# Attention with a guard over the upper levels, stacks through DRAM and score tiles in pairs

### What does this kernel compute?

```python
x = x + attention(layernorm(x))          # x: 2 x 1024 x 128 f32, 16 heads of 8 columns
x = x + mixture(layernorm(x))            # 8 experts of 256 hidden columns, top 2 by softmax gate

# attention: for each query a window of 64 keys, and 4 levels of 8 pooled keys each
As = [S_local] + [q @ Kprev_pooled[l] for l in 1..4]
mn = min over the five of max(A, axis=-1)          # shift of the exponent
exps = [exp(A - mn) for A in As]                   # levels are weighted by 8, 16, 32, 64
out = (exps[0] @ Vwin + sum_l scale[l] * exps[l] @ Vprev_pooled[l]) / esum

# mixture
for e in range(8):
    a, b = split(x @ W1[e].T + b1[e])
    out += ((a * sigmoid(b)) @ Wo.T + bo) * comb[..., e]
```

### Which lines change?

- The guard's shift is now the maximum over the three upper levels alone, in one reduction per step: two steps of four 96-column matmuls per unit in place of four steps of two 256-column ones.
- From unit 1 on the stacks are read back from DRAM: queries, keys and pooled keys of a batch are written there once in three row blocks (high, low, high), and one DMA brings a unit's `qst` or `kst` in place of three; `pkm` is filled by four DMAs directly, and ACT's and DVE's spreading stays for unit 0 alone.
- `vpool` has one buffer per batch, and batch 0's last tiles no longer have to finish before unit 4's first. The end of a unit is two copies into `stage` and two DMAs in place of four copies.
- PE's order takes two score tiles, then value products until at most three tiles are left. `P_RING` goes from 5 to 6.
- The bar is applied by PE for two of eight local tiles in place of four; DVE masks six.
- Of the 52 matmuls of zeros in the start-up 46 stay; the 68 after it go.
- At the start POOL, ACT and DVE share out the clearing of buffers and the split of the weights in another way.

```diff
@@ -145,11 +146,9 @@
 ACT_LAST = {"v", "hidT"}
 ACT_FIRST = {"xT", "qk", "kp", "x2T"}
 LAG = 3
-GUARD_AT = [2, 0, 0, 5, 3, 1, 0]
-
-
-HEADS_AT = {(u, (5 if u == NG - 1 else 6) + j): [(u + 2, j)] for u in range(UNITS - 2) if u + 2 != NG for j in range(GH)}
-HEADS_AT.update({(NG - 1, 0): [(NG, 0), (NG, 1)], (NG - 1, 1): [(NG, 2), (NG, 3)]})
+GUARD_AT = [6, 4, 4, 4, 4, 4, 4]
+
+
...
-    s += [*[("heads", 0, j) for j in range(GH)], ("weight columns",), ("v", 0, 0), *[("guard", 0, m) for m in range(4)], ("shift", 0), ("shiftT", 0)]
-    s += [("v", 0, 1), *[("heads", 1, j) for j in range(GH)]]
+    s += [*[("heads", 0, j) for j in range(GH)], ("weight columns",), ("v", 0, 0), *[("guard", 0, m) for m in range(2)], ("shift", 0), ("shiftT", 0), ("second buffers",)]
+    s += [("v", 0, 1)]
...
     beside = {
-        0: {0: [("pv", 0)], 3: [("stat", 1, 0)], 8: [("stat", 1, 1), ("apply", 1, 0)]},
-        1: {2: [("apply", 1, 1)], 4: [("xT", 1, 0)], 5: [("xT", 1, 1)]},
-        2: {4: [("pool", 1)], 5: [("qk", 1, 0, 0)], 6: [("qk", 1, 0, 1)], 7: [("kp", 1), ("qk", 1, 1, 0), ("qk", 1, 1, 1)]},
+        0: {0: [("pv", 0)], 3: [("stat", 1, 0)], 5: [("stat", 1, 1)], 7: [("apply", 1, 0)], 9: [("apply", 1, 1)]},
+        1: {2: [("xT", 1, 0)], 4: [("xT", 1, 1)], 6: [("pool", 1)], 8: [("qk", 1, 0, 0)], 9: [("qk", 1, 0, 1)]},
+        2: {0: [("kp", 1)], 2: [("qk", 1, 1, 0)], 4: [("qk", 1, 1, 1)], 8: [("pv", 1)]},
         3: {9: [("v", 1, 0)]},
-        4: {0: [("v", 1, 1)], 2: [("norm", NG - 1)], 5: [("rden", 0)], 8: [("spread", 0, 0)],
-            9: [("spread", 0, 1), ("proj", 0, 0), ("proj", 0, 1)]},
-        5: {5: [("stat2", 0, 0)], 8: [("apply2", 0, 0)]},
-        6: {0: [("x2T", 0, 0)], 4: [("stat2", 0, 1)], 7: [("apply2", 0, 1)], 8: [("gate weights",), ("x2T", 0, 1)]},
+        4: {0: [("v", 1, 1)]},
+        5: {1: [("rden", 0)], 5: [("spread", 0, 0)], 6: [("spread", 0, 1), ("proj", 0, 0)], 7: [("proj", 0, 1)], 8: [("stat2", 0, 0)]},
+        6: {0: [("stat2", 0, 1)], 1: [("apply2", 0, 0)], 3: [("apply2", 0, 1)], 4: [("x2T", 0, 0)], 8: [("gate weights",), ("x2T", 0, 1)]},
...
     for u in range(UNITS):
-        for i in range(SPU):
-            s.append(("score", u, i))
-            if unmasked:
-                mask()
-            if i >= 2:
-                local.append((u, i - 2))
-                unmasked.append((u, i - 2))
-            if len(local) > LAG:
+        for i in range(0, SPU, 2):
+            for n in (i, i + 1):
+                s.append(("score", u, n))
+                if unmasked:
+                    mask()
+                if i >= 2:
+                    local.append((u, n - 2))
+                    unmasked.append((u, n - 2))
...
-                first = GUARD_AT[u]
-                if first <= i < first + 4:
-                    s.append(("guard", u + 1, i - first))
...
-        if u % NG == NG - 1:
+            for n in (i, i + 1):
+                s += beside.get(u, {}).get(n, [])
+                if u + 1 < UNITS:
+                    first = GUARD_AT[u]
+                    if first <= n < first + 2:
+                        s.append(("guard", u + 1, n - first))
+                    if n == first + 1:
+                        s.append(("shift", u + 1))
+                    if n == first + 2:
+                        s.append(("shiftT", u + 1))
+        if u == UNITS - 1:
             mask()
             while local:
-                if len(local) == 1 and u == NG - 1:
-                    s.append(("pv", 1))
                 attend()
-            if u == UNITS - 1:
-                s += norms + [("gate", 0, 3)]
-            norms.clear()
+            s += norms + [("gate", 0, 3)]
...
-P_RING = 5
+P_RING = 6
...
-MASK_BY_PE = (1, 3, 5, 7)
-STILL = {("xT", 0, 0): 14, ("xT", 0, 1): 10, ("kp", 0): 8, ("guard", 0, 0): 10, ("shiftT", 0): 4, ("score", 0, 0): 6}
-STILL.update({("shiftT", u): 4 for u in range(1, UNITS)})
-STILL.update({("guard", u, 0): 2 for u in range(1, UNITS)})
-STILL.update({("score", u, 0): 2 for u in range(1, UNITS)})
-STILL[("spread", 0, 0)] = 4
+BARRED_BY_PE = (2, 5)
+IDLE = {("xT", 0, 0): 14, ("xT", 0, 1): 2, ("kp", 0): 6, ("guard", 0, 0): 12, ("shiftT", 0): 4, ("score", 0, 0): 8}
...
+        rden, stage = denom[0:H, :], denom[WIN:WIN + VC, :]
+        q_dram, k_dram = ([nc.dram_tensor(f"{n}_rows{b}", (SLOTS * P, T), F32).ap() for b in range(B)] for n in ("q", "k"))
+        p_dram = [nc.dram_tensor(f"p_rows{b}", (SLOTS * P, NB * LK), F32).ap() for b in range(B)]
...
+                wait_gen_done(sp, ("qk", b, 0, 1))
+                spill(q_dram[b][0:P, :], q_hi, q_spilled[b])
+                spill(q_dram[b][P:SLOTS * P, :].rearrange("(n p) t -> p n t", n=2), arena[:, 0:2, :], q_spilled[b])
+
...
             def load_queries(u):
 
                 b, g, s = u // NG, u % NG, u % 2
-                rows = slice(g * HR, (g + 1) * HR)
...
+                if u == 0:
+                    wait_gen_done(sp, ("qk", 0, 0, 1))
+                    for n, src in enumerate((q_hi, q_hi, q_lo)):
+                        move(qst[s][n * HR:(n + 1) * HR, :], src[g:P:NG, :]).then_inc(qst_in[s], 16)
+                    return
+                sp.wait_ge(q_spilled[b], 32)
                 if u >= 2:
...
-                    wait_unit_loads(sp, u - 2, QMK)
-                for n, src in enumerate((q_hi, q_hi, q_lo)):
-                    move(qst[s][n * HR:(n + 1) * HR, :], src[rows, :]).then_inc(qst_in[s], 16)
+                if u == 2:
+                    wait_unit_loads(sp, 0, QMK)
+                sp.dma_start(qst[s][0:SR, :].bitcast(F32), q_dram[b][g:SLOTS * P:NG, :]).then_inc(qst_in[s], 16)
 
             def load_pooled(u):
 
                 b, g, s = u // NG, u % NG, u % 2
...
-                load_pooled(u)
+                if u == 0:
+                    wait_gen_done(sp, ("kp", 0))
+                    for n, src in enumerate((kpool_hi, kpool_lo, kpool_hi)):
+                        move(pks[n * HR:(n + 1) * HR, :], src[g:P:NG, :]).then_inc(pks_in, 16)
+                    return
+                sp.wait_ge(p_spilled[b], 32)
+                if u == 1:
+                    sp.wait_ge(blank_act, 4)
+                else:
+                    sp.wait_ge(score_full, (u - 2) * SPU + 2)
+                for j in range(GH):
+                    sp.dma_start(pkm[s][j:SR:GH, :, j, :].bitcast(F32),
+                                 p_dram[b][GH * j + g:SLOTS * P:GH * NG, :].rearrange("r (c k) -> r c k", k=LK)).then_inc(pkm_in[s], 16)
...
             def load_head_queries(u):
 
-                s = u % 2
...
                 for j in range(GH):
-                    move(qmk[s][j:SR:GH, j, :], qst[s][j:SR:GH, :]).then_inc(qmk_in[s], 16)
-
...
+                    if u == 0:
+                        move(qmk[s][j:SR:GH, j, :], qst[s][j:SR:GH, :]).then_inc(qmk_in[s], 16)
+                    else:
+                        sp.dma_start(qmk[s][j:SR:GH, j, :].bitcast(F32), q_dram[b][GH * j + g:SLOTS * P:GH * NG, :]).then_inc(qmk_in[s], 16)
...
-            def load_denominators(b):
-
-                sp.wait_ge(norm_done, NG * (b + 1))
-                for g in range(NG):
-                    sp.dma_start(dcomp[g * HR:(g + 1) * HR, :], denom[g * HR:g * HR + GH, :]).then_inc(den_in, 16)
+            def gather_outputs(u):
+
+                g = u % NG
...
+                if u == NG:
+                    wait_gen_full(sp, ("proj", 0, 1))
+                    sp.wait_ge(rden_in, 16)
+                sp.dma_start(dcomp[rows, :], stage[HR:VC, :]).then_inc(den_in, 16)
+                sp.dma_start(attT[rows, :], stage[0:HR, :]).then_inc(value_in, 16)
...
             load_queries(0)
             load_pooled(0)
+            spill_queries(0)
             load_keys(0)
+            spill_pooled(0)
             load_head_queries(0)
+            spill_keys(0)
             load_queries(1)
             for u in range(UNITS):
                 load_shift(u)
                 if u == 0:
                     load_pooled(1)
+                if u + 1 < UNITS:
+                    load_keys(u + 1)
+                    load_head_queries(u + 1)
+                if u >= 2 and u != NG + 1:
+                    gather_outputs(u - 2)
                 if u == NG - 2:
-                    load_local(u + 1)
-                elif u == NG - 1:
-                    load_stacks(u + 1)
-                    load_stacks(u + 2)
-                    load_local(u + 1)
-                elif u + 1 < UNITS:
-                    if u == NG:
-                        load_denominators(0)
-                    if u + 2 < UNITS:
-                        load_stacks(u + 2)
-                    if u == NG:
-                        load_reciprocals(0)
-                    load_local(u + 1)
+                    spill_queries(1)
+                    spill_pooled(1)
+                    spill_keys(1)
+                if u == NG:
+                    gather_outputs(NG - 1)
+                elif u == NG + 1:
+                    load_reciprocals(0)
```

(199 more changed lines are left out.)

79 lines of the change are left out of this document (26 added, 53 removed).

### What did one profiled run look like?

One profiled execution on the slowest core, in us unless ns is written; L12 is line 12 of the kernel. 1 busy time (PEld: TensorE's weight loads), 2 busy tenths in 40 slices (PEclk: granted clock), 3 DMA queues, 4 the chain that ended last, 5 costly groups with the idle time before them and its releaser, 6 DMA issues.

```text
span 324.9 us, 7035 instructions
## 1 busy us (share of the span) xinstructions
PE 296.2 (91%) x2472; PEld 238.9 (74%) x2472; DVE 200.0 (62%) x614; ACT 176.7 (54%) x364; POOL 135.6 (42%) x223
## 2 busy tenths in 40 slices
PE   6497898989999998599989799989999999999995
PEld 4375796867877787449868688866888867888884
DVE  6985248683661644523718237757687798777773
ACT  3434385547286869222494745673449555555552
POOL 3990101330102002000132537147788668888882
PEclk9969559998699999956999965899999999999999
DMA  8006325254014400520643254010000000000000
GB/s 221 23 9 154 91 46 126 55 125 104 6 27 105 123 10 4 120 73 17 144 118 132 74 161 164 3 18 8 9 8 10 10 9 10 16 9 10 12 13 19
DMA packets 12883, 19.48 MB, mean 60 GB/s; under 512 B 2352, under 2 KB 8624, under 8 KB 12848
## 3 DMA queue, kind: packets, MB, share of 16 engines
q1 hardware_dynamic: 12704, 18.64, 22.1%
q10 hardware_dynamic: 144, 0.39, 0.5%
HBM read 6.18 MB, written 1.05 MB: 22 GB/s over the span
## 4 chain that ended last, share of the span: by engine, by line
PE 65%; DVE 13%; ACT 10%; issue 6%; DMA 3%; SPq 2%; POOL 0%; ACTq 0%; DVEq 0%
PE bank L1046 11%; PE bank L1048 10%; PE bank L1047 10%; PE bank L1197 7%; PE bank L1057 6%; PE bank L1167 3%; PE bank L1179 3%; PE bank L1105 3%; ACT pkm L441 2%; PE bank L1154 2%; PE bank L1176 2%; DVE xnorm L828 2%; PE bank L1113 2%; PE bank L1120 2%; SPq L465 1%
## 5 line engine op out<-in xcount | busy, mean ns | idle before, releaser
L676 POOL TENSOR_TENSOR work<-work 128x256 f32<-128x256 f32 x110 | 80.7, 738 | 30.6 <-DVE work L1029 18.0
L1029 DVE SCALAR_TENSOR_TENSOR work<-bank,comb,work 128x256 f32<-128x256 f32 x128 | 58.9, 480 | 25.4 <-ACT work L785 24.2
L785 ACT ACTIVATE work<-bank 128x256 f32<-128x256 f32 x128 | 48.3, 384 | 44.9 <-PE bank L1048 43.5
L759 ACT ACTIVATE work<-bank 128x512 f32<-128x512 f32 x64 | 37.2, 592 | 31.6 <-PE bank L1179 31.3
L616 POOL COPY vaug<-vwin 128x64 f32<-128x64 f32 x64 | 15.8, 295 | 79.1 <-PE bank L1201 44.9
L1197 PE MATMUL bank<-work,vaug 128*36 128x64 f32 x1024 | 44.9, 236 | 0.4 <-DVE work L976 0.3
L1057 PE MATMUL bank<-still 128*128 128x512 f32 x120 | 42.6, 477 | 1.6 <-DVE still L882 1.4
L1197 PEld LDWEIGHTS bank<-work,vaug 128*36 128x36 f32 x1024 | 34.4, 122 | 10.7 <-issue 4.9
L976 DVE TENSOR_TENSOR work<-work,const 128x512 f32<-128x512 f32 x32 | 23.7, 739 | 18.6 <-ACT work L759 18.3
L592 POOL TENSOR_TENSOR rstd<-veps,nhalf 128x4 f32<-128x4 f32 x8 | 9.6, 1204 | 56.2 <-DVE veps L820 56.1
L1179 PE MATMUL bank<-qmk,kst 98*128 98x256 f32 x128 | 30.3, 322 | 1.0 <-ACT work L759 0.6
(11 more groups left out here) (165 smaller groups left out, 546.2 us busy)
## 6 DMA issues: line engine op xcount, KB each, us to landing
qst<-arena SPq DMA_DIRECT2D x24, 128.0 KB, 2.3
kst<-arena SPq DMA_DIRECT2D x24, 128.0 KB, 2.3
qmk<-qst SPq DMA_DIRECT2D x32, 96.0 KB
w_stage<-w SPq DMA_DIRECT2D x6, 512.0 KB, 4.6
pks<-kpool_hi SPq DMA_DIRECT2D x16, 64.0 KB, 2.0
xnorm<-w SPq DMA_DIRECT2D x2, 512.0 KB, 4.5
out<-yout SPq DMA_DIRECT2D x16, 64.0 KB, 1.5
xres<-x SPq DMA_DIRECT2D x2, 256.0 KB, 4.7
```

The lines of the kernel that those rows point to most:

```text
L676: gp.tensor_tensor(gacc[t % 2][:, :], gacc[t % 2][:, :], gtmp[(adds - 1) % TMP_RING][:, :], ALU.add).then_inc(acc_done, 1)
L759: act.activation(prob[lo % P_RING][:, :, :, :], bank[sc % SCORE_BANKS][:, :].rearrange("p (c j q) -> p c j q", c=2, j=GH), ACT.Exp).then_i ...
L785: act.activation(sig[hn % SIG_RING][:, :], bank[hn % HID_BANKS][:, HID:2 * HID], ACT.Sigmoid).then_inc(sig_done, 1)
L1029: dve.scalar_tensor_tensor(dst[:, :], bank[hn % HID_BANKS][:, 0:HID], comb[:, t, e:e + 1], sig[hn % SIG_RING][:, :], ALU.mult, ALU.mult).t ...
```

### What were the times without the change?

| | us |
|---|---|
| median of 3 runs | 326.1 |
| lowest, highest run | 321.95, 332.24 |
| profiled execution, its own time | 326.66 |
| span of that execution | 324.9 |
| PE busy (matmuls) | 296.2 (91%) |
| DVE busy | 200.0 (62%) |
| ACT busy | 176.7 (54%) |
| POOL busy | 135.6 (42%) |
| mean granted PE clock | 0.905 of full speed |

### What did the forecast say?

TensorE was taken to bound attention. Bars and guard 13.8 us plus zeros 10.9 us, less 6 us for a lower clock, gave 18.7 us won: 326.1 to about 307.5 us, range 296 to 321.

### Faster or slower?

Change in run time: +3.1%.

The changed kernel takes 334.39 us (median of 10 runs, 332.71 to 335.77), the kernel before 326.49 us beside it (10 runs). It is 1.0308, with a 95% interval of 1.0257 to 1.0358: slower by 3%, where 307.5 us had been forecast.

A forecast was written before the change was run, and what follows sets the result against it.

The forecast's parts named there:

- Bars and guard 13.8 us: Attention stage: removing half the bar matmuls (5.7 us) and about 8.1 us of guard scores wins 13.8 us.
- Zeros: 10.9 us won where the wait goes too: Attention stage: of 21.8 us for 60 removed matmuls of zeros, half (10.9 us) counts as won time.
- less 6 us that a lower clock takes back: Attention stage: without zeros TensorE has more gaps, so a lower clock takes back 6 us.
- The border between the batches: From last value product to transpose (118.75 to 136.34 us): 17.6 us with little real TensorE work; perhaps half goes.
- ScalarE and VectorE don't bound a unit: Attention: ScalarE loses 19.5 us of spreadings, VectorE gains 12.1 us of masks against most guard maxima; neither bounds a unit.
- The DMAs through DRAM start a unit ahead and should land in time: Attention stage: transfers through DRAM start one unit early and should arrive in time; no size given.
- The way to be slower: Attention: without zeros TensorE's clock is 0.72 or less, not about 0.9; ends near 337 us; slower had chance 0.10.

### Why was the prediction wrong?

The main cause of the slowdown is where the change puts the guard. The guard is the work that, while TensorE is at one unit of attention (four heads of one batch, ten score tiles), finds the shift that the next unit's first scores need. It began at the unit's first tile in three of seven units, and one to five tiles later in the others; the change puts it at the fifth tile (the seventh in the first unit). Its tail, from the transpose through a copy on VectorE and two DMAs of SyncE to the next unit's first scores, takes 8.0 us in a unit that was followed in the trace, against 7.5 us before. So the next unit's scores now wait for it: 34.3 us over eight units, against 0.4 us. With the guard alone moved to the first tiles of the unit, the changed kernel took 308.24 us in place of 334.39, and its waits for the shift fell to 19.0 us. Of the 26.4 us by which the profiled span shrank, 10.5 us were idle time of TensorE, and 15.9 us were busy time of the same matmuls, which ran at a higher granted clock (0.871 in place of 0.831).

Of the 34.3 us, 15.3 us stood at the five units whose wait went with the early guard. Another 14.9 us stood at two units where SyncE also issues the shift late, behind other transfers, and 4.0 us at the first unit, which has no unit before it. Where the guard had stood latest in the kernel before (the sixth tile), the wait is the smallest of the eight, 1.2 us.

Point by point:

- *"Bars and guard 13.8 us."* Their busy time on TensorE fell by 7.1 and 6.9 us, 14.0 together, where 5.7 and 8.1 had been forecast: the sum is right because the two misses cancel. That 14.0 us less of busy time is as much time won isn't shown.
- *Zeros: 10.9 us won where the wait goes too, less 6 us that a lower clock takes back.* No run shows this net of 4.9 us. The kernel before without its 60 matmuls of zeros took 0.9997 (0.9938 to 1.0056) of its time: taken out alone, they win nothing. In the changed kernel TensorE's idle time did not go but grew, from 28.7 to 53.2 us.
- *The border between the batches, 17.6 us with "little real work" for TensorE.* The drain did go: from the first pooled scores of batch 1 to the next transpose one wait of 1.21 us is left. But the 17.6 us had been misread. The chain of waits ran through other engines there, yet TensorE was busy for 12.87 of them, 3.0 with zeros, and waited 3.53 us at the longest.
- *ScalarE and VectorE don't bound a unit.* ScalarE didn't. VectorE had a part: in the unit that was followed it came to the copy of the shift 3.2 us after the transpose, and with the guard early TensorE waits 5.6 us for its masks, in three waits.
- *"The DMAs through DRAM start a unit ahead and should land in time."* This is the step that failed. It looked at the loads of the stacks and left out the one transfer that can't start a unit ahead, the shift, although the edit of the steps at which the guard stands was there to read. The sum had a term for the guard's work and none for its place. What should have been compared is the time from guard to landed shift with what TensorE has left to do in the unit: in the unit that was followed TensorE had 7.3 us of work left when the guard began, and the shift landed 11.7 us after that.
- *The way to be slower.* It was named with about the time that came (337 us), by a clock of 0.72 or less for most of attention that stretches the remaining work by a quarter, some 25 us. Much of this came: from 40 to 195 us the granted clock was 0.75 (0.89 before, from 40 to 175 us), and the matmuls that the change left took 23.3 us longer. But the reason given, that the zeros are gone, was the smaller one: with the zeros still gone and the guard early, 15.9 us of busy time went again. Ten matmuls of zeros in each wait of the late guard, which leave the shift as late, brought only 6.75 us (334.39 to 327.64 us), so the clock alone is the smaller part and the late shift the larger.

With the guard early the changed kernel took 308.24 us, close to the forecast of 307.5 us; in part that is chance, as it still waits 19.0 us for the shift, which the sum did not hold. It isn't shown that the parts add up as they were summed, since of the other parts only the zeros were tried alone. With the guard early, 15.7 us of the waits left stood at two units whose shift lay ready 9.4 and 9.8 us before SyncE came to issue it; moved forward in its order, both waits went, the kernel took 303.61 us, and TensorE waited 12.9 us for pooled keys instead. The same reordering with the late guard changed nothing (335.01 us). What the pairing of score tiles, the larger ring of probabilities and the way through DRAM do each by itself stays open.

The page "DMA: Bandwidth & Descriptors" of the Trainium skill (Anatomy of one DMA — SWDGE (gpsimd) path) says, in a section on DMAs that GpSimd issues, that a semaphore wait happens on the issuing sequencer, ahead of dispatch. The traces agree for SyncE: a shift whose copy began at 82.33 us and took 0.27 us was issued at 91.98 us, behind transfers of the same engine that waited for something else.

### What carries over to other kernels?

When a step that feeds the next round is made cheaper and moved, price its place first: count from its start to the landing of its last DMA, and compare that with the work which the bounding engine still has before it needs the result. Filler matmuls are worth what the clock behind them is worth, here 6.75 us in one kernel and nothing in another. And a DMA that is needed next goes into an in-order queue ahead of those that wait for later events, but whatever it overtakes has a user too.

### What did the runs show of the hardware?

TensorE's clock fell behind these waits. The same 16 pooled-score matmuls took 3.59 us behind a wait of 4.41 us, at a granted clock of 0.50 (1.2 GHz of 2.4; 87.3 to 91.0 us), and with the guard early 1.97 and 1.87 us where no wait preceded them, at a granted clock of 1.00. The page "TensorE: Matmul & The Clock Gate" of the Trainium skill (Loop structure matters more than you think) says that a loop that waits for a DMA ahead of its matmuls runs them cold; the trace agrees with these numbers. A lower mean clock by itself told little: 0.871 went with the changed kernel with its guard early (308.24 us), 0.905 with the slower kernel before.
